# A decoder block on one core: batch 1's context projections ahead of batch 0's second norm, and two row-score steps ahead of batch 1's tail

## The chip, the cores and the metric

One core of one Trainium2 chip runs the whole kernel as a single launch. The metric is device time in microseconds (us). Five engines work at once, each through its own list of instructions in order: TensorE (PE), VectorE (DVE), ScalarE (ACT), GpSimd (POOL) and SyncE (SP), which here only issues DMAs. They meet through semaphores: an instruction that finishes adds to one, and a `wait_ge` holds an engine's list until the count is reached.

## The reference

A pre-norm decoder layer on x of shape (2, 256, 128), in fp32, with a context of shape (2, 512, 128):

```
x = x + attn(layernorm(x))            # 8 heads of 16, 2 key/value heads, causal window of 32, a sink in the denominator
x = x + xattn(layernorm(x), ctx)      # 16 heads of 8, 512 context keys: softmax(q k / sqrt 8) v, then Wo
x = x + ffn(layernorm(x))             # router softmax over 8 experts, top 2, gated expert of width 256
```

The cross attention is where the change lies: `kp = ctx @ Wk.T` and `vp = ctx @ Wv.T` for each of the two batches, `qp = layernorm(x1) @ Wq.T`, scores for 16 heads x 256 queries x 512 keys, a softmax over the keys and the product with the values.

## The kernel before

The kernel is written by hand, engine by engine, in one block; the order of the calls in each engine's function is the order of its instructions. It has four stages.

**First attention.** Each batch's 256 rows are normalised on DVE (with one power on POOL for the reciprocal root), turned on PE (`turn`), projected (`queries1`, `keys1`, `values1`), scored against the window (`scores1`), exponentiated on ACT (`softmax1`), turned on DVE (`turn_p`), multiplied with the values on PE (`outputs1(t)` for tiles t = 0 to 3, two tiles a batch), normalised on DVE (`outputs1(b)`), turned and projected on PE (`turn_outputs1`, `project1`), and added to x (`residual1`, which also takes the moments of the second norm). The last steps of batch 1 are its tail.

**Context projections.** `context_keys(b)` (line 881) makes the 128 x 512 keys of batch b in PSUM bank 4, `context_values(b)` (line 889) its values. Keys are kept as three bf16 terms: ACT writes the highest (`key_highs`), the rest is taken by `key_mids0` and two DVE subtractions for batch 0, and by `keys_out1` on ACT and `split_keys1` on POOL (lines 342 to 346) for batch 1. SP then stacks them by DMA: `stack_keys(b)` issues 8 DMAs of 128 KB (line 256) from `kparts` to `kst`, `stack_queries` 8 of 64 KB a batch (line 265) from `qparts` to `qst`.

**Cross attention as a loop of steps g.** 32 steps, 16 a batch. In each, PE makes row scores of one head pair and 128 queries (`row_head`, line 967), DVE takes their maxima over 512 keys (`row_maxima`, line 749). Four steps make a unit u. When a unit's maxima are there, POOL splits them into bf16 terms (`split_max`), PE turns them (`single("maxima", u)`, line 920), ACT copies them (line 469) and SP writes them by DMA into the query stack (`stack_maxima`, line 271). The transposed scores (`key_heads`, line 983) follow 9 steps behind the row scores and need that DMA (`d_nm`) at the first step of each unit; ACT exponentiates them (line 453) and PE multiplies with the values 2 steps later (`weighted_values`, line 1010). The second norm's turn of batch 1 (`xn2`) stands at step 4, its query projection (`q2`) at step 5, the maxima of unit u at step 4u + 6. All these single items share PSUM bank 7 (`M7`), in the order of the list `USES`, through the semaphore `m7_read`.

**Experts.** From step 33 on, 32 chunks of gate and up projections (lines 1025, 1028), activations, down projections (line 1044) and their weighted sum on DVE (line 741).

In the kernel before, batch 1's keys are projected at step 1 and its values at step 4. Row step 0 stands ahead of `turn_outputs1(1)` on PE and its maxima ahead of `residual1(1)` on DVE; row step 1 stands inside the loop. PE's front of the loop reads:

```
            turn_outputs1(0)
            project1(0)
            context_values(0)
            single("xn2", 0)
            single("q2", 0)
            outputs1(2)
            outputs1(3)
```

and SP's list of DMAs after the input loads:

```
            stack_keys(0)
            stack_queries(0, range(NPAIR))
            stack_maxima(0)
            stack_keys(1)
            stack_maxima(1)
            stack_queries(1, range(0, 4))
            stack_maxima(2)
```

Of the kernel before, what the change touches and what calls it, by code (L numbers as in the profile page):

```python
# [22 lines left out]
P = 128  # L23
B, S, D = 2, 256, 128
# [3 lines left out]
NKT = SK // P  # L28
H1, KV, HD1, WIN = 8, 2, 16, 32
H2, HD2 = 16, 8  # L30
# [39 lines left out]
def build(nc, x, ctxT, pack1, pack2, maskc, gu, dn, db, out):  # L70
# [5 lines left out]
    with ExitStack() as ctx:  # L76
# [133 lines left out]
        BACKGROUND = {4: ("xn2", 1), 5: ("q2", 1), 28: ("o2T", 0), 29: ("y2", 0), 32: ("xn3", 0), 33: ("router", 0), 36: ("cwT", 0), 37: ("bias", 0)}  # L210
        KEYS1_STEP, VALUES1_STEP = 1, 4
        Y2_STEP, ROUTER_STEP = (g for g in sorted(BACKGROUND) if BACKGROUND[g][0] in ("y2", "router"))
# [19 lines left out]
        AV_BANK, OT_BANK, Y_BANK = (6, 7, 5, 6), (6, 5), (7, 6)  # L232
        Q_BANK, KE_BANK, KO_BANK, V_BANK, CTX_BANK = 7, (4, 5), (5, 6), (6, 5), 4
        s2_bank = lambda g: 2 - 2 * (g % 2)
        XNT_BANK = (6, 3)
        M7 = 7
# [4 lines left out]
        def _(sp):  # L241
# [7 lines left out]

            def stack_keys(b):  # L250
                sp.wait_ge(ones_ready, 1)
                sp.wait_ge(khi_ready, b + 1)
                sp.wait_ge(kmid_ready, b + 1)
                sp.wait_ge(kparts_ready, b + 1)
                for pair in range(NPAIR):
                    sp.dma_start(kst[:, pair, b * SK:(b + 1) * SK],  # L256
                                 kparts[2 * pair * HD2:2 * (pair + 1) * HD2, :, b * SK:(b + 1) * SK]).then_inc(d_kst[b * QUADS + pair // 2], 16)
# [14 lines left out]

            stack_keys(0)
            stack_queries(0, range(NPAIR))
            stack_maxima(0)
            stack_keys(1)
            stack_maxima(1)
            stack_queries(1, range(0, 4))
            stack_maxima(2)
            stack_queries(1, range(4, NPAIR))  # L280
            for u in range(3, UNITS):
# [34 lines left out]
        def _(pool):  # L316
# [20 lines left out]
            def split_keys1():  # L337

                cols = slice(SK, 2 * SK)
                pool.wait_ge(khi_ready, B)  # L340
                pool.wait_ge(k32_ready, 1)
                nc.gpsimd.tensor_tensor(kres1, k32, kparts[:, 1, cols], ALU.subtract).then_inc(ksplit, 1)
                pool.wait_ge(ksplit, 1)
                nc.gpsimd.tensor_copy(kparts[:, 4:6, cols], kres1.unsqueeze(1).to_broadcast([P, 2, SK])).then_inc(kmid_ready, 1)
                pool.wait_ge(kmid_ready, B)
                nc.gpsimd.tensor_tensor(kparts[:, 0, cols], kres1, kparts[:, 4, cols], ALU.subtract).then_inc(kparts_ready, 1)

            for k, (n, b) in enumerate(((1, 0), (1, 1), (2, 0), (2, 1))):

                if k == 2:  # L350
                    split_max(pool, 0)
                    split_keys1()
                    for u in range(1, UNITS - 1):
                        split_max(pool, u)
                if k == 3:
                    split_max(pool, UNITS - 1)
                    for chunk in range(Y2_CHUNK):
                        gate_times_up(pool, chunk)
                pool.wait_ge(var_ready, B + 1 + k)
                nc.gpsimd.tensor_tensor(rstd[:, n, 2 * b:2 * b + 2], veps[:, n, 2 * b:2 * b + 2], mhalf[:, 0:2], ALU.pow).then_inc(rstd_ready, 1)  # L360
# [5 lines left out]
        def _(act):  # L366
# [36 lines left out]
            def context_values(b):  # L403

                act.wait_ge(v2_ps, b + 1)
                act.wait_ge(vaug_ones, 1)
                nc.scalar.activation(vaug[:, NKT * b:NKT * (b + 1), :, 0:HD2],
                                     psb(CTX_BANK).rearrange("p (t h d) -> p t h d", t=NKT, d=HD2), ACT.Copy).then_inc(vaug_ready, 1)

# [29 lines left out]
            outputs1(0)  # L439
            context_values(0)  # L440
            single("xn2", 0)
            softmax1(1)
            single("q2", 0)
            outputs1(1)

# [38 lines left out]
            for g in range(LAST + 1):  # L484
# [7 lines left out]
                for kind, k in uses_at(g):  # L492
                    if kind not in ("maxima", "outputs"):
                        single(kind, k)
                if g == KEYS1_STEP:
                    key_highs(1)
                    keys_out1()
                if g == VALUES1_STEP:
                    context_values(1)
                if g in chunk_at:  # L500
# [8 lines left out]
        def _(dve):  # L509
# [110 lines left out]
            turn_p(0)  # L620
            values1(1)
            turn_p(1)
# [4 lines left out]
            dve.wait_ge(kmid_ready, 1)  # L627
            nc.vector.tensor_tensor(kparts[:, 0, 0:SK], kres0, kparts[:, 4, 0:SK], ALU.subtract).then_inc(kparts_ready, 1)
            maxima1(1)
            residual1(0)  # L630
# [120 lines left out]
            outputs1(1)  # L751
            row_maxima(0)
            for g in range(LAST + 1):
                if 1 <= g < STEPS:
                    row_maxima(g)
# [29 lines left out]
        def _(pe):  # L785
            mm = nc.tensor.matmul
            cols = lambda b: slice(b * S, (b + 1) * S)

            def turn(b):
                for t in range(2 * b, 2 * b + 2):  # L790
                    pe.wait_ge(xn_ready, t + 1)
                    last = nc.tensor.transpose(ps[:, XNT_BANK[b], t % 2 * P:(t % 2 + 1) * P], xn[:, 0, t, :], identf)
                last.then_inc(xnT_ps, 1)
# [26 lines left out]
            def scores1(b):  # L820
# [5 lines left out]
                if b:  # L826
                    pe.wait_ge(sub_ready, 2 * b)
                else:
                    pe.wait_ge(xnT_ready, B)
                for r in range(PAIRS1):  # L830
# [10 lines left out]
            def outputs1(t):  # L841
# [6 lines left out]
                if t == 1:  # L848
                    pe.wait_ge(q1_ready, B)
                if t == 3:  # L850
                    pe.wait_ge(oT1_ready, 1)
# [31 lines left out]
            def context_values(b):  # L883
                if b == 0:
                    pe.wait_ge(kres_ready, 1)
                else:
                    pe.wait_ge(k32_ready, 1)
                for k in range(NKT * b, NKT * (b + 1)):
                    last = mm(ps[:, CTX_BANK, (k % NKT) * P:(k % NKT + 1) * P], ctx_sb[:, k * P:(k + 1) * P], xcol("wv"), start=True, stop=True)
                last.then_inc(v2_ps, 1)  # L890
# [10 lines left out]
            keys1(1)  # L901
            values1(1)
            outputs1(0)
            outputs1(1)
            scores1(1)

# [36 lines left out]
            project1(0)  # L943
            context_values(0)
            single("xn2", 0)
            single("q2", 0)
# [24 lines left out]
            def key_heads(g, k):  # L971
# [7 lines left out]
                else:  # L979
                    pe.wait_ge(x1_ready, B)  # L980
                    pe.wait_ge(vaug_ready, B)
                for j in range(2):
# [4 lines left out]
            def scores(g):  # L987

                rows, keys = 1 <= g < STEPS, LAG2 <= g < STEPS + LAG2
                if keys and (g - LAG2) % 4 == 0:  # L990
# [63 lines left out]

            row_waits(0)
            row_head(0, 0)
            row_head(0, 1)
            turn_outputs1(1)
            project1(1)
            for g in range(LAST + 1):  # L1060
# [6 lines left out]
                for kind, k in uses_at(g):  # L1067
                    if kind != "maxima":
                        single(kind, k)
                if g == KEYS1_STEP:  # L1070
                    context_keys(1)
                if g == VALUES1_STEP:
                    context_values(1)
                if g == FFN_FROM:
# [46 lines left out]
```

## Time and profile before

| | |
|---|---|
| median of 3 runs | 156.4 us (156.32 to 157.08) |
| the profiled execution's own time | 156.57 us |
| its span, first to last instruction | 154.8 us |
| mean granted TensorE clock | 0.923 |
| busy: PE, DVE, ACT, POOL | 127.3, 119.7, 80.3, 44.0 us |
| chain that ended last: PE, DVE, ACT, issue, DMA, SPq | 49, 28, 7, 5, 4, 4% |

Times in the trace count from the span's start. Batch 0's first attention ends at about 25 us, the loop of steps begins at 34 us, the transposed scores at 52 us, the experts at about 90 us. A granted clock of 1.00 is 2.4 GHz and one of 0.50 is 1.2 GHz. Idle time of an engine is shown in brackets in front of the instruction that it waited for, with what released it. The timelines merge neighbouring instructions of a line: "x8" is eight of them, and the duration is of all of them together.

### The profile page before, as it was taken

The page shows a single profiled execution, that of the slowest core. Times are in us where ns is not written, and L with a number is a line of the kernel's source. Part 1 is how long each engine was busy: PE and PEld are TensorE (multiplying, and loading weights), DVE is VectorE, ACT ScalarE, POOL GpSimd, SP SyncE. Part 2 cuts the span into 40 slices and gives each one's busy share as a digit, 9 for nine tenths or more (in the row PEclk, how much of TensorE's full clock was granted, in tenths as well). Part 3 has the DMA queues.
Part 4 walks back from the last instruction along what each step waited for, and adds up shares of the span by engine and source line. Part 5 has one row for each costly group of instructions (what it writes and reads, how often), then busy time and mean ns, then how long its engine had stood idle before and what let it go on. Part 6 is the DMA issues. An engine that isn't in the chain of part 4 may idle for free.

```text
span 154.8 us, 3154 instructions
## 1 busy us (share of the span) xinstructions
PE 127.3 (82%) x1108; PEld 78.1 (50%) x1108; DVE 119.7 (77%) x303; ACT 80.3 (52%) x176; POOL 44.0 (28%) x85
## 2 busy tenths in 40 slices
PE   0188894586793798999998997999999998799962
PEld 0055563344170333434444353545778796588861
DVE  6544697856967987989999668656589998999983
ACT  3022722600523377879887876787453653564610
POOL 8260001000163220210221211433344652454530
PEclk9999999855559569999999999999999999999999
DMA  5999205835000574400000000000000000010001
GB/s 141 320 381 329 62 0 93 175 62 83 0 4 0 111 166 71 74 7 4 4 4 0 6 4 4 0 0 4 2 2 0 0 4 0 0 34 2 0 4 34
DMA packets 8256, 8.49 MB, mean 55 GB/s; under 512 B 809, under 2 KB 6321, under 8 KB 8241
## 3 DMA queue, kind: packets, MB, share of 16 engines
q1 hardware_dynamic: 7952, 7.47, 19.7%
q10 hardware_dynamic: 288, 0.82, 1.7%
q8 instruction: 9, 0.15, 0.4%
q14 instruction: 7, 0.05, 0.1%
HBM read 4.75 MB, written 0.26 MB: 32 GB/s over the span
## 4 chain that ended last, share of the span: by engine, by line
PE 49%; DVE 28%; ACT 7%; issue 5%; DMA 4%; SPq 4%; POOL 1%; DVEq 0%; ACTq 0%; POOLq 0%
PE ps L1010 9%; PE ps L967 6%; PE ps L1025 5%; PE ps L983 5%; PE ps L1044 4%; PE ps L1028 4%; DVE big L730 4%; SPq L256 4%; DVE big L711 3%; DVE xbo L741 3%; DVE m L749 3%; PE ps L857 3%; DMA xs<-x 3%; PE ps L881 2%; DMA qst<-nmp 2%
## 5 line engine op out<-in xcount | busy, mean ns | idle before, releaser
L749 DVE TENSOR_REDUCE m<-ps 128x2 f32<-128x1024 f32 x32 | 38.4, 1222 | 5.3 <-PE ps L967 4.8
L453 ACT ACTIVATE pT<-ps 128x512 f32<-128x512 f32 x64 | 34.7, 597 | 8.5 <-PE ps L983 8.3
L313 POOL TENSOR_TENSOR big<-big 128x256 f32<-128x256 f32 x32 | 25.0, 782 | 33.3 <-DVE big L714 33.3
L967 PE MATMUL ps<-kst,qst 64*128 64x512 bf16 x64 | 20.7, 452 | 3.6 <-DVE m L749 2.7
L1025 PE MATMUL ps<-xnT,wexp 128*128 128x256 f32 x64 | 20.2, 398 | 1.7 <-DVE big L711 1.7
L983 PE MATMUL ps<-qst,kst 64*128 64x256 bf16 x128 | 20.8, 286 | 0.9 <-ACT pT L453 0.8
L1010 PE MATMUL ps<-pT,vaug 128*32 128x256 f32 x256 | 20.9, 399 | 0.0
L478 ACT ACTIVATE big<-ps,bup 128x256 f32<-128x256 f32 x32 | 15.0, 469 | 10.6 <-PE ps L1028 10.3
L482 ACT ACTIVATE big<-big 128x256 f32<-128x256 f32 x32 | 13.2, 414 | 11.6 <-DVE big L711 11.0
L1028 PE MATMUL ps<-xnT,wexp 128*128 128x256 f32 x64 | 19.0, 379 | 0.0
L1044 PE MATMUL ps<-wexp,big 128*128 128x128 f32 x128 | 17.1, 279 | 1.3 <-DVE xbo L741 1.3
L1044 PEld LDWEIGHTS ps<-wexp,big 128*128 128x128 f32 x128 | 15.9, 191 | 3.6 <-issue 1.7
L711 DVE TENSOR_SCALAR big<-ps,w 128x256 f32<-128x256 f32 x32 | 15.2, 475 | 2.1 <-PE ps L1025 1.9
L730 DVE SCALAR_TENSOR_TENSOR big<-big 128x256 f32<-128x256 f32 x32 | 13.9, 433 | 0.2
L714 DVE TENSOR_SCALAR big<-big 128x256 f32<-128x256 f32 x32 | 9.7, 303 | 5.3 <-ACT big L478 5.2
L1028 PEld LDWEIGHTS ps<-xnT,wexp 128*128 128x128 f32 x64 | 12.2, 190 | 1.6
L967 PEld LDWEIGHTS ps<-kst,qst 64*128 64x128 bf16 x64 | 5.4, 98 | 14.9 <-issue 10.9
L1025 PEld LDWEIGHTS ps<-xnT,wexp 128*128 128x128 f32 x64 | 10.0, 190 | 4.5 <-DVE big L711 2.5
L360 POOL TENSOR_TENSOR rstd<-veps,mhalf 128x2 f32<-128x2 f32 x4 | 2.8, 698 | 32.5 <-DVE veps L528 32.5
L299 POOL CAST nmq<-m 128x8 bf16<-128x8 f32 x8 | 1.5, 192 | 32.3 <-DVE m L749 32.3
L741 DVE SCALAR_TENSOR_TENSOR xbo<-ps,cwh,xbo 128x128 f32<-128x128 f32 x32 | 9.6, 340 | 1.0 <-PE ps L1044 1.0
L983 PEld LDWEIGHTS ps<-qst,kst 64*128 64x128 bf16 x128 | 6.7, 96 | 6.8 <-ACT pT L453 5.3
(128 smaller groups left out, 155.1 us busy)
## 6 DMA issues: line engine op xcount, KB each, us to landing
wexp<-gu SPq DMA_DIRECT2D x1, 2048.0 KB, 11.5
kst<-kparts SPq DMA_DIRECT2D x16, 128.0 KB, 3.2
qst<-qparts SPq DMA_DIRECT2D x16, 64.0 KB, 2.4
ctx_sb<-ctxT ACTq DMA_DIRECT2D x1, 512.0 KB, 5.0
w<-pack SPq DMA_DIRECT2D x1, 412.0 KB, 5.6
w<-pack ACTq DMA_DIRECT2D x1, 290.0 KB, 3.7
xs<-x SPq DMA_DIRECT2D x2, 128.0 KB, 4.5
out<-xbo SPq DMA_DIRECT2D x2, 128.0 KB, 1.9
```

Source lines behind the costliest of these rows:

```text
L313: nc.gpsimd.tensor_tensor(gu3[:, n % 2, :], g1[:, n % 2, :], u3[:, n % 2, :], ALU.mult).then_inc(gu3_ready, 1)
L453: nc.scalar.activation(pT2[:, g % RING, 1 - k:4:2, :], psb(4 + k).rearrange("p (j q) -> p j q", j=2), ACT.Exp, scale=float(HD2) ** -0.5).t ...
L478: nc.scalar.activation(u1[:, n % 2, :], ps[:, 2 + n % 2, 0:S], ACT.Identity, bias=bias_u).then_inc(u1_ready, 1)
L711: nc.vector.tensor_scalar(g1[:, n % 2, :], ps[:, n % 2, 0:S], bias_g, 7.0, ALU.add, ALU.min).then_inc(g1_ready, 1)
L730: nc.vector.scalar_tensor_tensor(act_sb[:, m % AHEAD, c, :], th[:, n % 2, :], 1.0, gu3[:, n % 2, :], ALU.add, ALU.mult).then_inc(act_ready, 1)
L749: nc.vector.tensor_reduce(m2[:, qt, 2 * pair:2 * pair + 2], ps[:, s2_bank(g):s2_bank(g) + 2, :], AX.X, ALU.max, negate=True).then_inc(m2_r ...
L967: last = mm(psb(s2_bank(g) + s), qst[half, pair, b, qt * P:(qt + 1) * P], kst[half, pair, b * SK:(b + 1) * SK], start=True, stop=True)
L983: last = mm(ps[:, 4 + k, j * S:(j + 1) * S], kst[half, 2 * quad + j, k0:k0 + P], qst[half, 2 * quad + j, b, :], start=True, stop=True)
L1010: last = mm(ps[32 * k:32 * k + 32, 6, 0:S], vaug[:, b * NKT + step, 4 * quad + k, :], pT2[:, g % RING, k, :], start=(step == 0), stop=(ste ...
L1025: mm(ps[:, n % 2, 0:S], gu_sb[:, e, c * P:(c + 1) * P], xnT[:, 2, b * S:(b + 1) * S], start=True, stop=True).then_inc(g_ps, 1)
L1028: mm(ps[:, 2 + n % 2, 0:S], gu_sb[:, e, FI + c * P:FI + (c + 1) * P], xnT[:, 2, b * S:(b + 1) * S], start=True, stop=True).then_inc(u_ps, 1)
L1044: last = mm(ps[:, 4 + m % 2, j * D:(j + 1) * D], act_sb[:, m % AHEAD, c, j * P:(j + 1) * P], dn_sb[:, e, c, :], start=(c == 0), stop=(c == ...
```

## The change

- **PE**: `context_values(1)` and `context_keys(1)` move from steps 4 and 1 to right behind `context_values(0)`, ahead of `single("xn2", 0)`. The values of batch 1 get a bank of their own (5, `CV_BANK`). `values1(1)` moves from ahead of `outputs1(0)` to behind `outputs1(1)`. `turn(1)` writes bank 7 instead of bank 3 and waits for `q1_ready`; `scores1(0)` therefore needs no `xnT_ready` of batch 1. Row steps 0 and 1 both stand ahead of `turn_outputs1(1)`.
- **ACT**: the copies follow: `context_values(1)` behind `context_values(0)`, `key_highs(1)` and `keys_out1` behind `single("q2", 0)`.
- **DVE**: `values1(1)` moves behind the last key subtraction of batch 0; `row_maxima(0)` and `(1)` stand ahead of `residual1(1)`.
- **POOL**: `split_keys1` moves ahead of batch 1's power of the second norm, and waits for `on1_ready` of both batches; `split_max(0)` follows them.
- **SP**: the first four key DMAs of batch 1 move ahead of `stack_maxima(0)`; the other four and the first four query DMAs of batch 1 stand between `stack_maxima(0)` and `stack_maxima(1)`, and the last four query DMAs ahead of `stack_maxima(2)`.

The diff, without the definitions that only follow from it:

```diff
-        KEYS1_STEP, VALUES1_STEP = 1, 4
-        Q_BANK, KE_BANK, KO_BANK, V_BANK, CTX_BANK = 7, (4, 5), (5, 6), (6, 5), 4
+        Q_BANK, KE_BANK, KO_BANK, V_BANK, CTX_BANK, CV_BANK = 7, (4, 5), (5, 6), (6, 5), 4, (4, 5)
-        XNT_BANK = (6, 3)
+        XNT_BANK = (6, 7)
...
-            stack_keys(0)
+            stack_keys(0, range(NPAIR))
             stack_queries(0, range(NPAIR))
+            stack_keys(1, range(0, 4))
             stack_maxima(0)
-            stack_keys(1)
+            stack_keys(1, range(4, NPAIR))
+            stack_queries(1, range(0, 4))
             stack_maxima(1)
-            stack_queries(1, range(0, 4))
+            stack_queries(1, range(4, NPAIR))
             stack_maxima(2)
-            stack_queries(1, range(4, NPAIR))
...
                 pool.wait_ge(k32_ready, 1)
+                pool.wait_ge(on1_ready, B)
...
+                if k == 1:
+                    split_keys1()
                 if k == 2:
-                    split_max(pool, 0)
-                    split_keys1()
-                    for u in range(1, UNITS - 1):
+                    for u in range(UNITS - 1):
                         split_max(pool, u)
...
             context_values(0)
+            context_values(1)
             single("xn2", 0)
             softmax1(1)
             single("q2", 0)
+            key_highs(1)
+            keys_out1()
             outputs1(1)
...
-            values1(1)
             turn_p(1)
...
             nc.vector.tensor_tensor(kparts[:, 0, 0:SK], kres0, kparts[:, 4, 0:SK], ALU.subtract).then_inc(kparts_ready, 1)
+            values1(1)
             maxima1(1)
...
             row_maxima(0)
+            row_maxima(1)
             for g in range(LAST + 1):
-                if 1 <= g < STEPS:
+                if 2 <= g < STEPS:
                     row_maxima(g)
...
             def turn(b):
+                if b:
+                    pe.wait_ge(q1_ready, 1)
...
                 if b:
                     pe.wait_ge(sub_ready, 2 * b)
-                else:
-                    pe.wait_ge(xnT_ready, B)
...
+                if t == 2:
+                    pe.wait_ge(vaug_ready, B)
...
-            values1(1)
             outputs1(0)
             outputs1(1)
+            values1(1)
             scores1(1)
...
             context_values(0)
+            context_values(1)
+            context_keys(1)
             single("xn2", 0)
...
-                    pe.wait_ge(vaug_ready, B)
+                    pe.wait_ge(k32_ready, 1)
...
-            row_waits(0)
-            row_head(0, 0)
-            row_head(0, 1)
+            for g in range(2):
+                row_waits(g)
+                row_head(g, 0)
+                row_head(g, 1)
             turn_outputs1(1)
             project1(1)
...
-                if g == KEYS1_STEP:
-                    context_keys(1)
-                if g == VALUES1_STEP:
-                    context_values(1)
```

## Rows read from the trace of the kernel before

**Rows 1.** Busy time by stretch, 60 to 70 us; then PEclk, DMA share, GB/s.
```profile
60.00:70.00 10.00, 10.00 (x109) 4.18 (x108) 9.28 (x12) 8.57 (x19) 1.58 (x8) 1.00 0.24 41
```

**Rows 2.** The timeline of PE around the wait for unit 1's maxima.
```profile
55.64 1.08 PE L1010 MATMUL ps<-pT,vaug 128*32 128x256 f32 x8
...
58.79 0.39 PE L967 MATMUL ps<-kst,qst 64*128 64x512 bf16 x1 [0.92 <-DMA qst<-nmp]
...
60.75 0.64 PE L1010 MATMUL ps<-pT,vaug 128*32 128x256 f32 x8
```

**Rows 3.** The chain that ended last, 24 to 60 us: start, us, what.
```profile
24.71 0.43 DVE x L607
...
26.97 0.61 DVE xn L534 x2
...
27.72 0.42 PE ps L915 x2
...
32.11 1.98 PE ps L857 x32
...
38.50 2.00 PE ps L881 x2
...
43.69 1.71 PE ps L889 x8
...
48.28 0.44 DVE qparts L646
...
49.48 0.58 SPq L271
...
55.37 0.60 SPq L256
...
56.01 2.73 DMA qst<-nmp
```

**Rows 4.** The timeline of DVE, from batch 1's residual on.
```profile
37.99 0.42 DVE L607 TENSOR_TENSOR x<-ps,xbo 128x256 f32<-128x256 f32 x1 [1.34 <-PE ps L871]
...
41.09 3.48 DVE L749 TENSOR_REDUCE m<-ps 128x2 f32<-128x1024 f32 x3
45.98 1.23 DVE L749 TENSOR_REDUCE m<-ps 128x2 f32<-128x1024 f32 x1 [1.41 <-PE ps L967]
```

**Rows 5.** PE busy time by stretch, PEclk, DMA share, GB/s.
```profile
24.00:30.00 6.00, 2.61 (x20) 0.96 0.71 139
...
43.20:46.50 3.30, 3.30 (x14) 0.50 0.02 5
...
53.40:56.80 3.40, 3.40 (x22) 0.50 0.78 164
```

**Rows 6.** The page's 40 slices, 3.87 us each: granted clock in tenths.
```profile
PEclk9999999855559569999999999999999999999999
```

**Rows 7.** The timeline of PE, first attention.
```profile
12.31 0.63 PE L831 MATMUL ps<-msk 128*128 128x256 bf16 x4 [0.56 <-ACT xnT L372]
...
13.87 1.12 PE L881 MATMUL ps<-ctx_sb,w 128*128 128x512 f32 x2
...
18.16 1.08 PE L817 MATMUL ps<-w,xnT 128*128 128x32 f32 x8 [0.36 <-ACT kpad L376]
19.17 2.15 PE L857 MATMUL ps<-big,v 32*32 32x128 f32 x64
...
24.31 1.06 PE L889 MATMUL ps<-w,ctx_sb 128*128 128x128 f32 x8
```

**Rows 8.** The timeline of SP: DMA issues.
```profile
31.57 5.03 SPq L265 DMA_DIRECT2D qst<-qparts  x8
```

**Rows 9.** DMA issues by tile: count, KB each, median us to landing.
```profile
qst<-qparts SPq DMA_DIRECT2D x16, 64.0 KB, 2.4
...
qst<-nmp SPq DMA_DIRECT2D x8, 16.0 KB, 1.8
```

**Rows 10.** The timeline of POOL: the first of three key splits.
```profile
44.48 1.16 POOL L342 TENSOR_TENSOR big<-big,kparts 128x512 f32<-128x512 f32 x1
```

More of the change, by code:

```diff
@@ L248, in _, with stack_keys @@
             sp.dma_start(db_sb[:, :], db).then_inc(d_dn, 16)
-            def stack_keys(b):
+            def stack_keys(b, pairs):
                 sp.wait_ge(ones_ready, 1)
@@ L254, in stack_keys @@
                 sp.wait_ge(kparts_ready, b + 1)
-                for pair in range(NPAIR):
+                for pair in pairs:
                     sp.dma_start(kst[:, pair, b * SK:(b + 1) * SK],
@@ L407, in context_values @@
                 nc.scalar.activation(vaug[:, NKT * b:NKT * (b + 1), :, 0:HD2],
-                                     psb(CTX_BANK).rearrange("p (t h d) -> p t h d", t=NKT, d=HD2), ACT.Copy).then_inc(vaug_ready, 1)
+                                     psb(CV_BANK[b]).rearrange("p (t h d) -> p t h d", t=NKT, d=HD2), ACT.Copy).then_inc(vaug_ready, 1)
             def outputs1(b):
@@ L494, in _ @@
                         single(kind, k)
-                if g == KEYS1_STEP:
-                    key_highs(1)
-                    keys_out1()
-                if g == VALUES1_STEP:
-                    context_values(1)
                 if g in chunk_at:
@@ L886, in context_values @@
                 else:
-                    pe.wait_ge(k32_ready, 1)
+                    pe.wait_ge(v1_ready, B)
                 for k in range(NKT * b, NKT * (b + 1)):
-                    last = mm(ps[:, CTX_BANK, (k % NKT) * P:(k % NKT + 1) * P], ctx_sb[:, k * P:(k + 1) * P], xcol("wv"), start=True, stop=True)
+                    last = mm(ps[:, CV_BANK[b], (k % NKT) * P:(k % NKT + 1) * P], ctx_sb[:, k * P:(k + 1) * P], xcol("wv"), start=True, stop=True)
                 last.then_inc(v2_ps, 1)
@@ L987, in scores @@
             def scores(g):
-                rows, keys = 1 <= g < STEPS, LAG2 <= g < STEPS + LAG2
+                rows, keys = 2 <= g < STEPS, LAG2 <= g < STEPS + LAG2
                 if keys and (g - LAG2) % 4 == 0:
@@ L1069, in _ @@
                         single(kind, k)
-                if g == KEYS1_STEP:
-                    context_keys(1)
-                if g == VALUES1_STEP:
-                    context_values(1)
                 if g == FFN_FROM:
```

## The prediction

> **What bounds the kernel now.** I first read the page's table of busy time and its slices, then the chain that ended last, in order of time, and then the timelines of the engines around each place where the chain changes engine. From 60 us on PE is busy 10.00 of 10 us at the full clock, with DVE at 9.28 [rows 1]; nothing there waits for a DMA, so whatever the stage before 60 us gives up arrives at the end unshortened, and whatever is won inside the loop's cover is worth nothing. The change must therefore be judged by one instant: the start of step 13, the first step that needs unit 1's maxima, at 58.79 us, for which PE sat idle 0.92 us [rows 2].
>
> Back from there the chain is: the DMA of unit 1's maxima (56.01, landing 2.73 us later), behind eight key DMAs on SP's queue (the last at 55.37 for 0.60), behind unit 0's maxima at 49.48, behind the query split of batch 1 on DVE that ends at 48.72 [rows 3]. That split comes after row maxima 5, which started 1.41 us late because PE was not there with its scores [rows 4]. PE was late because batch 1's context keys (2.00 us) and values (1.71 us) stood in its list at 38.50 and 43.69 [rows 3], at a granted clock of 0.50 [rows 5], the level of most of 31 to 58 us [rows 6]. In front of all that is batch 1's tail: residual at 37.99, 1.34 us after DVE had gone idle, waiting for the projection on PE [rows 4], behind the attention product of tile 3, which took 1.98 us at 32.11 [rows 3].
>
> **The change part by part**, in the profile's own time (156.57 us, span 154.8; 0.17 above the median of 156.4). I round to 0.05.
>
> *First attention.* The first scores need no longer wait for ACT's copy of batch 1's rows, a wait of 0.56 us [rows 7]; PE must still turn them, and the odd keys come at about 11.9, so some 0.35 of it goes. `values1(1)` (1.08 us) changes places with the product of tiles 0 and 1 (2.15 us) [rows 7]; PE's sum is the same, DVE gets tile 1's turn and the key residue about 1 us sooner, and what then binds is the second scores on PE, at about 21.35, as before (19.17 + 2.15). DVE had been late for them (it read them at 23.3 instead of about 22.95), so batch 0's residual comes at 24.4 instead of 24.71 [rows 3]. Gain 0.3. The new wait of `turn(1)` for `q1_ready` costs nothing: that copy is done when `keys1(0)` still runs on PE, and if not, its bound is one 256-column copy, 0.4 us.
>
> *The inserted projections.* Behind `context_values(0)`, PE had nothing until the turn of batch 0's second norm at 27.72: it started the values at 24.31 for 1.06 us [rows 3, 7], so it was free for 2.35 us. Into this go values of batch 1 (1.06 us by the same row) and keys (1.12 us, the row at 13.87 at the same speed) [rows 7]; 24.35 + 1.06 + 1.06 + 1.12 = 27.6, while the norm is now ready at 24.4 + 2.87 (residual to end of normalise, 24.71 to 27.58) [rows 3] = 27.25. So the turn comes at 27.6, still 0.1 to 0.2 ahead of before. ACT's copy of the added values fits into its idle time of that stretch; its two key copies stand behind `q2` of batch 0, where ACT waits over 5 us for batch 1's tail. If the clock were low here the two would cost 2.00 + 1.71 instead of 2.2: 1.5 to 1.8 more, uncovered.
>
> *The clock in batch 1's product.* Between 24 and 30 PE is busy 2.61 of 6 us and the clock is on its way down, to 0.50 until 46.5 [rows 5]. With 2.2 us more work there the stretch is about 80% busy, and I take it that the clock holds until tile 3's product (32 matmuls) has run, some 31.95 to 33.0: 1.07 us as half of the 2.15 [rows 7], instead of 1.98. The bounds are 0 and 0.9 us; I take the gain because it reads 0.96 on average over a stretch with only 2.61 us of work [rows 5], so that it fell only near its end.
>
> *Rows 0 and 1 ahead of the tail.* Query stacking starts at 31.4 instead of 31.57; each of the eight issues takes 0.63 us [rows 8] and lands 2.4 us later [rows 9], so row steps 0 and 1 find their data at 33.8 and 34.45. PE is then at the second pair until 35.0, and batch 1's `turn_outputs1` behind it, ready at 34.1 by DVE, waits 0.9 us: this gives back most of the faster product. Turn, copy and projection take 2.4 us before (35.57 to 37.96) and about 2.0 at the mixed clock: residual at 37.0 instead of 37.99. DVE covers the wait with maxima 0 and 1. With the clock low it is 37.7.
>
> *To row maxima 2.* Nothing now covers POOL's power: residual + 2.87 = 39.9, against 41.09 [rows 4]: gain 1.2 (low clock: 0.5). POOL's key split (three operations of about 1.15 us [rows 10]) starts behind `on1` at 34.1 and ends at 37.6, before the power is wanted at 38.5; at the low clock 38.7 against 39.2. It has 0.5 us of slack; beyond that each us of it delays normalise and all maxima queued behind it on DVE one for one.
>
> *Steps 2 to 6.* Maxima 2 to 4 take 3.48 us and maxima 5 another 1.2, without the 1.41 us of waiting, since the 3.7 us of projections have left PE [rows 3, 4]: 44.6. The query split takes 1.5 (47.2 to 48.72): 46.1, gain 2.6. PE's `q2` at the low clock is ready by 44.3, just ahead.
>
> *SP.* Unit 0's maxima are issued at 46.9 instead of 49.48. Unit 1's were issued 6.53 us later, behind eight key DMAs (5.8 us). Now four of these (2.9) and four query DMAs (4 x 0.63 = 2.5) stand there [rows 3, 8]: 0.4 less, so 53.0. The four key DMAs that are moved ahead wait for POOL at 37.6 and are out by 40.5, in SP's idle time. Landing is 1.8 (the median) to 2.73 (behind eight key DMAs) [rows 3, 9]: 54.8 to 55.7.
>
> *Step 13.* PE alone would have reached it at 57.87 (58.79 less 0.92) [rows 2] and now does 2.6 earlier, at 55.3. The later of the two is 55.3 to 55.7, against 58.79: 3.1 to 3.5, middle 3.3. The remaining query DMAs of batch 1 leave SP before 58, well ahead of step 16.
>
> Sum: 156.57 - 3.3 = 153.3. With the low clock in tile 3 it is about 154.0; against the median it would be 0.2 lower, which I leave out.
>
> Of TensorE's clock, the low level stands in steps 9 to 12 as before: PE is fully busy from 53.4 to 56.8 at 0.50 and gets the full clock at its end [rows 5], 4.9 us after step 9 began. The Trainium skill ("TensorE: Matmul & The Clock Gate", Part 1: The HAM clock gate) says that the throttled clock is the default and sustained activity releases it. That speaks against the change: the projections leave a stretch (38 to 46) whose activity helped to raise the clock at 46.5, and by the rule PE enters step 9 no warmer. The trace agrees that activity raised it and that it was lost again before step 9: the slices read 9 once, between 46 and 50, and then 5 [rows 6].
>
> **The rivals.**
> *A. The inserted projections run uncovered*, at the low clock, or as long as their slower rows: +1.7 us on the turn of `xn2(0)`, and tile 3 keeps its 1.98 us. Then the gain is 3.3 - 0.7 - 1.7 = 0.9 to 1.5: 155.1 to 155.7. Against it: the 0.96 of 24 to 30, in a stretch with less work [rows 5].
> *B. It doesn't reach the end*: the loop's pace from step 13 on is DVE's, at 9.28 of 10, or SP's query DMAs delay a unit: 155.9 to 157.2. Against it is PE's 10.00 of 10 [rows 1].
> *C. Slower: the clock stays low into the steady loop.* Rows-only steps keep PE less than half busy from 38 to 49. A value product takes 1.08 us at the low clock and 0.64 at the full one [rows 2], and the scores of a step about 0.3 more, so each step costs about 0.75 more. The low clock decides when it lasts over 4 steps longer than now, to about 62 us; at 6 steps it is 156.57 - 3.3 + 4.5 = 157.8. For it: 3.30 of 3.30 us busy at 0.50 before the first rise [rows 5]. Against it: every fully busy stretch ended in a rise.
> *D. More*: the clock also holds through the tail, and the maxima DMA lands in 1.8: 3.8 to 4.6, 152.0 to 152.8.
>
> **How the numbers follow.** Forecast, 152.8 to 154.7 (both clocks of tile 3, both landings): 0.60. A 0.17, B 0.10, C 0.06, D 0.07. The likeliest is 153.3. The range takes in D and most of A: 152.0 to 155.4. A measurement of this kernel can tell about 0.5%, 0.8 us, from no change; faster is the forecast, D and most of A (0.83), same is the rest of A and most of B (0.10), slower is C and a little of B (0.07).
>
> **What would show it.** Right: in the changed profile lines 889 and 881 run between 24.3 and 27.7 at clock 1.00; `xn2(0)` at 27.5 to 27.7; tile 3's product (line 857, the last 32) takes about 1.1 us; row maxima 2 start at 39.9, the wait of 1.41 us is gone, line 271's first issue is at 46.9 and its second at 53.0; step 13 starts near 55.5; from 60 us PE is again 10 of 10. Wrong: a granted clock below 1 before 28 (A), a start of step 13 that is 3 us earlier but an end that is not (B), or 0.50 beyond 60 us (C).

## The result and the profile after

The changed kernel takes 153.59 us (median of 4 runs, 153.06 to 153.83) against 156.51 us (median of 4, 156.32 to 157.08): 2.9 us less, and inside the range. The ratio, formed from undisturbed runs of both kernels, is 0.9866 with an interval of 0.982 to 0.991. That is nearer to 1 than the ratio of the two medians (0.981) and would be 2.1 us, so the gain is sure in sign and 2.1 to 2.9 us in size. The profiled execution took 153.06 us, with a span of 151.2 us against 154.8.

| | before | after |
|---|---|---|
| span | 154.8 | 151.2 |
| mean granted clock | 0.923 | 0.955 |
| busy: PE, DVE, ACT, POOL | 127.3, 119.7, 80.3, 44.0 | 123.3, 119.8, 80.3, 44.0 |
| chain: PE, DVE, ACT, issue, POOL, DMA, SPq | 49, 28, 7, 5, 1, 4, 4% | 50, 31, 5, 5, 4, 2, none |
| start of step 13 | 58.79 | 54.97 |
| from there to the end | 96.0 | 96.2 |

The last two lines carry the result: all of the gain is there when step 13 starts, and what follows takes as long as before. 0.26 us of it is chance, as the first turn on PE started at 6.78 instead of 7.04, before anything that was changed. The profile of the kernel before that the table uses is also not its best execution: a second one, further down, has step 13 at 57.42.

PE's timeline of the changed kernel, from the inserted projections to batch 1's tail, and at step 13 (start, us; in brackets idle time and who ended it), answers to [rows 7] and to the tile 3 row of [rows 3]:

```profile
24.33 1.95 PE L891 MATMUL ps<-w,ctx_sb 128*128 128x128 f32 x16
26.12 1.08 PE L883 MATMUL ps<-ctx_sb,w 128*128 128x512 f32 x2
27.55 0.41 PE L917 MATMUL ps<-w,xn 128*128 128x128 f32 x2 [0.35 <-DVE xn L533]
...
31.94 1.08 PE L859 MATMUL ps<-big,v 32*32 32x128 f32 x32 [1.17 <-DVE big L584]
33.90 0.39 PE L971 MATMUL ps<-kst,qst 64*128 64x512 bf16 x2 [0.88 <-issue]
34.46 0.39 PE L971 MATMUL ps<-kst,qst 64*128 64x512 bf16 x2 [0.17 <-DMA qst<-qparts]
34.78 0.44 PE L866 MATMUL ps<-w,on 128*128 128x128 f32 x2
...
54.40 0.64 PE L1014 MATMUL ps<-pT,vaug 128*32 128x256 f32 x8
54.97 0.39 PE L971 MATMUL ps<-kst,qst 64*128 64x512 bf16 x1
```

Both projections of batch 1 run at the full clock in PE's former idle time, and PE still waits 0.35 us for the norm, which is turned at 27.55. Tile 3's product takes 1.08 us. The second row pair waits 0.17 us for its query DMA, and the tail's turn follows at 34.78. Step 13 starts at 54.97 right behind step 12's value product, with no wait.

PE's busy time and granted clock in stretches of the changed kernel, against [rows 1] and [rows 5]. The first three lines are of PE alone; the last one has the columns of [rows 1]:

```profile
24.00:30.00 6.00, 4.61 (x38) 1.00 0.81 143
...
38.00:40.00 2.00, 0.00 (x0) 1.00 0.20 27
40.00:42.00 2.00, 1.13 (x4) 0.55 0.85 161
```

```profile
60.00:70.00 10.00, 10.00 (x112) 4.11 (x107) 9.17 (x10) 8.98 (x20) 1.18 (x6) 1.00 0.02 6
```

The clock fell at 40.2, after two microseconds in which PE did nothing, instead of at 29.5, and was back at 53.9; from 60 us on PE is busy all the time, as before.

DVE's timeline from batch 1's residual on, against [rows 4]:

```profile
36.68 0.41 DVE L606 TENSOR_TENSOR x<-ps,xbo 128x256 f32<-128x256 f32 x1
...
38.99 0.60 DVE L533 TENSOR_SCALAR xn<-x,mv,rstd 128x128 f32<-128x128 f32 x2 [0.80 <-POOL rstd L361]
39.51 4.61 DVE L748 TENSOR_REDUCE m<-ps 128x2 f32<-128x1024 f32 x4
44.25 0.42 DVE L642 TENSOR_TENSOR big<-ps,qparts 128x256 f32<-128x256 f32 x1
44.70 0.43 DVE L643 CAST qparts<-big 128x512 bf16<-128x512 f32 x1
45.17 0.43 DVE L645 TENSOR_TENSOR qparts<-big,qparts 128x256 bf16<-128x256 f32 x1
46.62 3.49 DVE L748 TENSOR_REDUCE m<-ps 128x2 f32<-128x1024 f32 x3 [1.03 <-PE ps L971]
```

Maxima 2 to 5 are one group of 4.61 us; the wait of 1.41 us is gone. POOL's and SP's timelines of the changed kernel, the latter against [rows 8]:

```profile
34.67 1.16 POOL L343 TENSOR_TENSOR big<-big,kparts 128x512 f32<-128x512 f32 x1 [7.90 <-DVE on L599]
...
37.01 1.15 POOL L347 TENSOR_TENSOR kparts<-big,kparts 128x512 bf16<-128x512 f32 x1
38.26 0.69 POOL L361 TENSOR_TENSOR rstd<-veps,mhalf 128x2 f32<-128x2 f32 x1
```

```profile
38.25 2.72 SPq L255 DMA_DIRECT2D kst<-kparts  x4
46.48 0.58 SPq L270 DMA_DIRECT2D qst<-nmp  x1
47.22 2.76 SPq L255 DMA_DIRECT2D kst<-kparts  x4
50.13 2.74 SPq L264 DMA_DIRECT2D qst<-qparts  x4
52.92 0.60 SPq L270 DMA_DIRECT2D qst<-nmp  x1
```

POOL's power starts 0.1 us behind the key split: there is no slack left. SP issues unit 1's maxima 6.44 us behind unit 0's; they land 1.98 us later, at 54.90, just before PE gets to step 13.

### The profile page after: what moved, and what is told of

Read it like the earlier page. It is cut to its first block, busy times and chain, and to the rows that moved or that the text cites. A ratio compares the mean times of both kernels' runs of the same rounds, so it can differ in the third digit from the quotient of the medians.

```text
span 151.2 us, 3157 instructions
## 1 busy us (share of the span) xinstructions
PE 123.3 (81%) x1108; PEld 75.6 (50%) x1108; DVE 119.8 (79%) x303; ACT 80.3 (53%) x176; POOL 44.0 (29%) x85
## 4 chain that ended last, share of the span: by engine, by line
PE 50%; DVE 31%; issue 5%; ACT 5%; POOL 4%; DMA 2%; DVEq 0%; POOLq 0%; ACTq 0%
PE ps L1014 10%; PE ps L971 7%; PE ps L987 6%; PE ps L1029 5%; DVE m L748 5%; PE ps L1048 4%; PE ps L1032 4%; DVE big L729 4%; DVE big L710 3%; DVE xbo L740 3%; DMA xs<-x 2%; PE ps L859 2%; DVE xn L533 2%; ACT big L482 2%; DVE big L713 1%
## 5 line engine op out<-in xcount | busy, mean ns | idle before, releaser
L1014 PEld LDWEIGHTS ps<-pT,vaug 128*32 128x32 f32 x256 | 5.1, 108 | 7.2 <-issue 5.4
```

The costliest lines, as they stand in the source:

```text
L1014: last = mm(ps[32 * k:32 * k + 32, 6, 0:S], vaug[:, b * NKT + step, 4 * quad + k, :], pT2[:, g % RING, k, :], start=(step == 0), stop=(ste ...
```

## The experiments

Times are medians. The change's neighbours ran on three chips, with 6 to 12 runs each; compare them with the changed kernel's 153.3 to 153.6.

**The changed kernel again**, on the chip of the next three.

> The changed kernel once more, as the base for its neighbours on this chip. All theories: 153.0 to 153.9, 2.7 to 3.4 us below the kernel before.

153.32 us (152.55 to 153.83), ratio 0.986 (0.977 to 0.996). The kernel before, run beside it, spread far more: 11 of its 23 runs took 153.90 to 156.21 us, with a median of 155.45, the other 12 took 156.30 to 161.89. In this profile of the changed kernel the clock fell at 34.0 us rather than 40.2. Two rows of DVE show what that costs:

```profile
37.63 0.42 DVE L606 TENSOR_TENSOR x<-ps,xbo 128x256 f32<-128x256 f32 x1 [0.55 <-PE ps L873]
...
40.38 4.61 DVE L748 TENSOR_REDUCE m<-ps 128x2 f32<-128x1024 f32 x4
```

The tail's projection is late by 0.55 us, and maxima 2 start 0.87 us later than in the first profile (0.19 of it was there when the inserted projections began, at 24.52 instead of 24.33, ahead of the clock's fall). Step 13 starts at 55.76. The time of this profile is 153.83, that of the first 153.06: one kernel, and the moment at which the clock falls makes up most of the difference.

**The projections back in the loop.**

```diff
             context_values(0)
-            context_values(1)
-            context_keys(1)
             single("xn2", 0)
...
+                if g == 1:
+                    context_keys(1)
+                if g == 4:
+                    context_values(1)
```

with ACT's copies at the same steps, POOL's split behind `split_max(0)` and SP's order of before. So this run undoes three things at once: the place of the projections, that of POOL's split, and SP's order.

> The changed kernel with one part undone: batch 1's context keys and values back at steps 1 and 4, with the POOL and SP order that goes with them. Theory (the projections are the main part: 1.4 us of waiting of row maxima 5, the clock in tile 3's product, 0.4 us of SP): it gives back 2.2 to 2.8 us, so 155.5 to 156.4, clock 0.50 from about 29.5, tile 3's product 1.9 to 2.0 us, step 13 at 57.9 to 58.5. Rival (the two row steps and the first attention's order carry the gain): it gives back under 1.2 us, under 154.8.

155.33 us (154.89 to 155.97): 2.0 us given back by the medians, a little under what was expected. The ratio to the kernel before is 1.000 (0.996 to 1.004), so that by the ratios nothing is left of the gain, and by the medians a third. Tile 3's product takes 1.93 us again, and step 13 starts at 58.13. But maxima 2 to 5 stayed one group of 4.61 us, from 40.77: no wait of 1.41 us. The clock was at 0.50 from 30.5 to 40.7, back at 1.00 until 47.5 and low again until 57.8, and PE's busy time and timeline show batch 1's values at the full clock, in 1.06 us instead of the 1.71 of [rows 3], with PE in time for row step 5:

```profile
42.00:44.00 2.00, 1.86 (x14) 1.00 0.00 0
```

```profile
32.13 1.93 PE L858 MATMUL ps<-big,v 32*32 32x128 f32 x32 [0.81 <-DVE big L585]
...
42.74 1.06 PE L890 MATMUL ps<-w,ctx_sb 128*128 128x128 f32 x8
43.73 0.39 PE L968 MATMUL ps<-kst,qst 64*128 64x512 bf16 x2
```

The time goes elsewhere, as DVE's and POOL's timelines of this kernel show:

```profile
45.30 0.42 DVE L643 TENSOR_TENSOR big<-ps,qparts 128x256 f32<-128x256 f32 x1
45.75 0.95 DVE L644 CAST qparts<-big 128x512 bf16<-128x512 f32 x1
46.74 1.26 DVE L646 TENSOR_TENSOR qparts<-big,qparts 128x256 bf16<-128x256 f32 x1
```

```profile
44.17 1.16 POOL L342 TENSOR_TENSOR big<-big,kparts 128x512 f32<-128x512 f32 x1
45.39 1.04 POOL L344 CAST kparts<-big 128x1024 bf16<-128x1024 f32 x1
46.51 1.21 POOL L346 TENSOR_TENSOR kparts<-big,kparts 128x512 bf16<-128x512 f32 x1
```

The cast and the last subtraction of the query split take 0.95 and 1.26 us instead of 0.43 and 0.43, each while one of POOL's key split operations runs: 1.35 us on the chain. Each ends 0.28 us behind the POOL operation beside it (46.70 behind 46.42, 47.99 behind 47.71). The first subtraction, one of whose inputs lies in PSUM, kept its 0.42 us although POOL's cast had begun. Batch 1's keys come so late in this kernel that their split on POOL meets the query split on DVE.

**SyncE's order of before.**

```diff
-            stack_keys(1, range(0, 4))
             stack_maxima(0)
-            stack_keys(1, range(4, NPAIR))
-            stack_queries(1, range(0, 4))
+            stack_keys(1, range(NPAIR))
             stack_maxima(1)
-            stack_queries(1, range(4, NPAIR))
+            stack_queries(1, range(0, 4))
             stack_maxima(2)
+            stack_queries(1, range(4, NPAIR))
```

> The changed kernel with SyncE's order of before. Theory: unit 1's maxima are issued 6.5 us behind unit 0's instead of 6.45, and land in 2.7 instead of 2.0 us behind eight key DMAs, so step 13 waits: it starts 0.6 to 1.0 us later, 154.1 to 154.7. Rival (SP's order is worth nothing, since PE would not have been ready): within 0.2 us of the changed kernel.

153.86 us against 153.32 on the same chip: 0.5 slower, between the two expectations (the single runs of the two kernels overlap, 152.64 to 154.87 here). Unit 0's maxima left at 47.24 and unit 1's at 53.80, 6.56 us apart where the changed kernel's second profile has 6.35, and the latter took 2.6 us to land instead of 2.0, behind eight key DMAs. Step 13 started at 56.61 against 55.76. PE did not wait for the DMA, which had landed at 56.42: at a clock that came back at 57.6 instead of 54.5, PE was 0.2 us later still. With the clock of the changed kernel's second profile, step 13 would have waited for the DMA until 56.42, 0.66 later than 55.76; that is an estimate from these times and was not measured. So the profile has two causes side by side, and the medians bound the order's worth at about 0.5 us.

**Row step 1 back inside the loop.**

```diff
-            for g in range(2):
-                row_waits(g)
-                row_head(g, 0)
-                row_head(g, 1)
+            row_waits(0)
+            row_head(0, 0)
+            row_head(0, 1)
             turn_outputs1(1)
```

and `row_maxima(1)` behind `residual1(1)`.

> The changed kernel with row step 1 back inside the loop on PE and DVE. Theory: turn_outputs1(1) no longer waits for the second query DMA (0.3 us on PE at 34.5), but maxima 1 come between residual and normalise and cost 1.2 us less the 0.8 us of POOL's power that they cover: 0.1 to 0.4 us slower than the changed kernel, 153.7 to 154.0. Rival (row 1 ahead carries its full maximum time): 1.0 to 1.3 us slower, 154.6 to 154.9.

153.68 us (152.70 to 153.85), 0.36 slower by the medians, within the spread. In its profile the residual came at 37.23, 0.4 earlier than in the changed kernel's second profile, maxima 1 took 38.58 to 39.8 in the place of POOL's power, and maxima 2 started at 40.22 against 40.38. Placing row 1 early neither wins nor loses anything that shows; the rival's 1.0 to 1.3 us did not come.

**Work in the gap, nothing moved.** The kernel before, with matmuls of the two projections' forms and no reader.

```diff
             context_values(0)
+            pe.wait_ge(v1_ready, B)
+            for k in range(NKT):
+                mm(ps[:, 5, k * P:(k + 1) * P], ctx_sb[:, k * P:(k + 1) * P], xcol("wv"), start=True, stop=True)
+            mm(psb(5), xcol("wk"), ctx_sb[:, 0:SK], start=True, stop=True)
             single("xn2", 0)
```

> The kernel before, with nothing moved: ten more matmuls of the forms of lines 889 and 881 behind context_values(0), into bank 5, whose result nobody reads. They take the place in which the change puts batch 1's projections. Theory of the clock (TensorE's low clock in tile 3's product came from PE's idle time ahead of it): the granted clock stays 1.00 until 32 or later, tile 3's product takes 1.1 instead of 1.98 us, and the kernel is 0.3 to 0.9 us faster although it does more work. Rival (the clock falls anyway, the two products are where they were): 1.98 us again and no change or 0.1 us slower.

155.61 us (six runs, 154.66 to 156.91 and one of 163.38; ratio 1.002, 0.994 to 1.010): not told from no change. The clock fell at 30.1 in this profile and was back at 33.5; tile 3's product took 1.64 us, and residual and maxima 2 came 0.83 and 0.84 us earlier than in [rows 4]. From 40.3 to 47.1 us the clock was full, and the wait of 1.41 us was gone here too. Of the 2.25 us won by then, 1.35 were lost in the query split, whose cast and subtraction took 0.95 and 1.26 us, as in the run with the projections in the loop; step 13 started at 57.78, 1.0 earlier than in [rows 2]. So added work is no sure way to keep the clock: PE was busy 4.38 of the 6 us from 24 to 30 here and 4.61 in the changed kernel, and one lost the clock at 30.1 and the other did not. And in the kernel before two costs take each other's place: at the low clock the projections hold up row step 5, at the full clock the query split comes soon enough to meet POOL's key split.

**The kernel before again**, for a second profile.

> The kernel before, for a second profile on another chip. Theory: POOL's key split (44.5 to 48 in the first profile) and DVE's query split of batch 1 (47.3 to 48.7) lie side by side, so an execution whose tile 3 product gets the high clock brings the query split into the key split and loses what it won: DVE's cast of the query split takes 0.95 and its last subtraction 1.26 us instead of 0.45 and 0.43, and the time is 154.5 to 155.8 instead of 156.4. Rival: the same timeline as the first profile, 156.3.

The profiled execution took 155.21 us, 1.4 less than the first one's 156.57; a second execution took 158.46. PE's timeline:

```profile
28.14 1.22 PE L917 MATMUL ps<-xnT,w 128*128 128x256 f32 x2 [0.47 <-ACT xnT L421]
29.41 1.93 PE L857 MATMUL ps<-big,v 32*32 32x128 f32 x32
31.84 1.08 PE L857 MATMUL ps<-big,v 32*32 32x128 f32 x32 [0.50 <-DVE big L585]
```

The clock fell at 27.9 here and was back at 31.3, before tile 3, whose product took 1.08 us. The query split's cast took 0.60 us instead of 0.45: half of the theory, a slight meeting with POOL's split (43.16 to 46.65), since the clock was at 0.50 from 34.7 to 44.9 and row maxima 5 waited 1.40 us. The cast ended 0.28 us behind POOL's last operation, as in the run with the projections in the loop. Step 13 started at 57.42 after a wait of 0.96 us for the same DMA as in [rows 2]. The gain of 0.9 us in tile 3 is therefore not the change's alone: the kernel before has it in some executions.

**POOL's split behind the power.**

```diff
-                if k == 1:
-                    split_keys1()
                 if k == 2:
+                    split_keys1()
                     for u in range(UNITS - 1):
                         split_max(pool, u)
```

> The changed kernel with POOL's key split behind batch 1's power instead of ahead of it. The profile of the changed kernel has the split end at 38.16, where the power could have started at 38.18. Theory (the split just hides): no change within 0.2 us; the key DMAs leave at 42.5 to 45.5, still ahead of unit 0's maxima at 46.5. Rival (it holds up the power): 0.3 us or more faster.

155.54 us (154.36 to 156.40), 2 us slower: both theories missed. The profile is of the shortest of the six runs. DVE's and POOL's timelines of this kernel:

```profile
38.37 2.26 DVE L532 TENSOR_SCALAR xn<-x,mv,rstd 128x128 f32<-128x128 f32 x2 [0.81 <-POOL rstd L360]
40.56 4.60 DVE L747 TENSOR_REDUCE m<-ps 128x2 f32<-128x1024 f32 x4
```

```profile
38.30 1.15 POOL L343 TENSOR_TENSOR big<-big,kparts 128x512 f32<-128x512 f32 x1
39.52 1.04 POOL L345 CAST kparts<-big 128x1024 bf16<-128x1024 f32 x1
40.63 1.15 POOL L347 TENSOR_TENSOR kparts<-big,kparts 128x512 bf16<-128x512 f32 x1
```

Two normalise operations, 0.60 us elsewhere, take 2.26 us. They are over 0.08 us behind the end of POOL's second operation (40.63 and 40.55), and maxima 2 wait for them. The maxima then run beside POOL's third operation at their usual 1.15 us each. The clock, low from 35.7 to 56.2, is the other part: step 12 to step 13 took 1.65 us here and 1.11 in the changed kernel, and step 13 started at 56.55, 1.58 later.

**The same, with POOL waiting for the normalise.**

```diff
                 if k == 2:
+                    pool.wait_ge(xn_ready, NT + 4)
                     split_keys1()
```

> The kernel with the key split behind the power, with one wait more: the split also waits until batch 1's second norm is normalised. With the split behind the power alone, the two normalise operations of DVE took 2.26 us instead of 0.60 while POOL's split ran beside them. Theory (the two engines hold each other up when DVE's operation and POOL's both read and write the same memory side, key DMAs have slack): the normalise is back at 0.60 us, the split runs beside row maxima at no cost, and the time is the changed kernel's, 153.2 to 153.8, although the keys come another 1.3 us later. Rival (the late key DMAs cost the 2 us): 155.3 or more.

153.84 us (12 runs, 152.72 to 155.17): back near the changed kernel's level, 0.2 to 0.5 us above it, though the keys come 1.3 us later still. The rows of DVE and POOL:

```profile
38.99 0.60 DVE L533 TENSOR_SCALAR xn<-x,mv,rstd 128x128 f32<-128x128 f32 x2 [0.80 <-POOL rstd L361]
39.50 4.61 DVE L748 TENSOR_REDUCE m<-ps 128x2 f32<-128x1024 f32 x4
```

```profile
39.67 1.15 POOL L343 TENSOR_TENSOR big<-big,kparts 128x512 f32<-128x512 f32 x1 [0.72 <-DVE xn L533]
...
42.00 1.15 POOL L347 TENSOR_TENSOR kparts<-big,kparts 128x512 bf16<-128x512 f32 x1
```

The split ran from 39.67 to 43.15 beside the maxima, and neither was slower. That settles the cause of most of the 2 us: the meeting of POOL's operations with DVE's normalise, not the late keys. Of the latter a little is seen: four query DMAs took 3.65 us to issue instead of 2.74, unit 1's maxima left at 53.83, and PE waited 0.89 us for them.

**The first attention's order undone.**

```diff
-        XNT_BANK = (6, 7)
+        XNT_BANK = (6, 3)
...
             keys1(1)
+            values1(1)
             outputs1(0)
             outputs1(1)
-            values1(1)
             scores1(1)
```

with the waits and DVE's order that belong to it.

> The changed kernel with the first attention's order undone: turn(1) into bank 3, the wait of the first scores for batch 1's copy, values1(1) ahead of the products on PE and ahead of tile 1's turn on DVE. Theory: batch 0's residual comes 0.2 to 0.4 us later and all behind it, 153.5 to 154.0. Rival (the new order is hidden by DVE's queue): within 0.1 us of the changed kernel.

153.85 us (12 runs, 153.03 to 155.27 and two of 159.31 and 159.44; ratio 0.994, 0.989 to 1.000). The median of the ten is 153.70, 0.1 to 0.4 above the changed kernel elsewhere and within the spread. In the profile residual and maxima 2 stood at 36.67 and 39.50, within 0.01 us of the changed kernel's 36.68 and 39.51. SP's first key DMA left at 23.31 instead of 22.66. Step 13, however, started 0.86 later, and the profiled run took 153.66 instead of 153.06:

```profile
54.82 1.08 PE L1014 MATMUL ps<-pT,vaug 128*32 128x256 f32 x8
55.83 0.39 PE L971 MATMUL ps<-kst,qst 64*128 64x512 bf16 x1
```

Step 12 stands at 53.85, as in the changed kernel (53.86), but it ran at the low clock, which ended at 55.9 instead of 53.9. So this part's worth was not shown, and two profiles that agree up to step 12 can differ by 0.9 us through the clock alone.

**Unit 1's maxima ahead of the query DMAs.**

```diff
             stack_keys(1, range(4, NPAIR))
-            stack_queries(1, range(0, 4))
             stack_maxima(1)
-            stack_queries(1, range(4, NPAIR))
+            stack_queries(1, range(NPAIR))
             stack_maxima(2)
```

> The changed kernel with batch 1's first four query DMAs behind unit 1's maxima on SyncE. Unit 1's maxima are issued 2.5 to 2.7 us earlier. Theory (in the changed kernel step 13 is bound by PE as well as by this DMA, within 0.1 us): no more than 0.2 us faster. Rival (the DMA is the bound): 0.4 us or more faster.

153.62 us (153.06 to 153.99): no change. Unit 1's maxima left at 51.26 instead of 52.92, and maxima 6 (46.66), step 12 (53.90) and step 13 (55.02, with no wait) stood where they were: PE was the bound.

**The clock kept up.** The changed kernel with unread matmuls in PE's idle time.

```diff
                 scores(g)
+                if g == 3:
+                    pe.wait_ge(k32_ready, 1)
+                for _ in range({3: 5, 6: 0, 7: 1, 8: 1}.get(g, 0)):
+                    mm(ps[:, CTX_BANK, 0:S], xcol("wk"), ctx_sb[:, 0:S], start=True, stop=True)
```

and two more behind `q2` at step 5.

> The changed kernel with nine more matmuls pairs of 256 columns into bank 4, which nobody reads, in PE's idle time of steps 3, 5, 7 and 8. Theory (from 40 us to 53.9 PE runs at the low clock for want of work, and this costs): the clock stays 1.00 through steps 3 to 12, row maxima 6 wait 0.7 instead of 1.03 us, steps 9 to 12 are shorter, but step 13 still waits for the maxima DMA: 0.3 to 0.7 us faster. Rival (these steps are DVE's, the clock costs nothing there): no change, or slower by what the added matmuls delay.

153.43 us (152.17 to 153.88): no gain that can be told from the spread, where 0.3 to 0.7 us was expected. The clock fell at 34.2 and was 1.00 from 41 us on. PE's timeline:

```profile
53.24 0.49 PE L987 MATMUL ps<-qst,kst 64*128 64x256 bf16 x3
...
55.51 0.39 PE L971 MATMUL ps<-kst,qst 64*128 64x512 bf16 x1 [1.09 <-DMA qst<-nmp]
```

Step 12 is done earlier, but step 13 waits 1.09 us for unit 1's maxima, issued at 53.50. Maxima 2 had started at 40.40 here, 0.89 later than in the first profile of the changed kernel, since the clock fell early; that delays unit 1's maxima as well. Against the changed kernel's second profile, whose clock fell as early, step 13 came 0.25 us sooner (55.51, 55.76). The two last experiments each take away one of two bounds that stand side by side.

**Both together**: the diffs of the last two.

> The changed kernel with both: the unread matmuls that keep the clock up, and batch 1's query DMAs behind unit 1's maxima. With the matmuls alone, step 13 waited 1.09 us for the maxima DMA and started at 55.5; with the DMAs alone PE was the bound. Theory: step 13 starts at 54.3 to 54.6, 0.8 to 1.2 us faster than the changed kernel, 152.3 to 152.9. Rival (DVE's row maxima set the pace of steps 9 to 13): no more than 0.3 us faster.

152.11 us, the lowest median of all. But the six runs are two groups, three of 150.99 to 151.15 and three of 153.07 to 153.26, and no run lies near the median between them: three of the executions are 2.2 to 2.5 us under the changed kernel's 153.3 to 153.6, the other three within 0.4 us of it. The ratio to the kernel before is 0.984 (0.967 to 1.001), which alone does not tell it from no change, and the changed kernel was not run beside it. The profile, one of the three at 151, shows the mechanism: unit 1's maxima leave at 50.12, and step 13 follows step 12 with no wait, at 53.11. That is over 1.2 us sooner than expected, and maxima 2 had started 1.2 us sooner than in the run with the matmuls alone (39.16 instead of 40.40), since the clock fell at 35.9 and was back at 39.3:

```profile
52.54 0.64 PE L1013 MATMUL ps<-pT,vaug 128*32 128x256 f32 x8
53.11 0.39 PE L970 MATMUL ps<-kst,qst 64*128 64x512 bf16 x1
```

The mean clock was 0.986 to 0.989 in the three runs at 151 and 0.977 in the others; why this makes 2 us was not traced.

In all fourteen profiles the instant that was taken as the judge held: from the start of step 13 to the end of the span it is 96.0 to 96.5 us.

## Why the prediction was right, and where it was not

- **The judge** (step 13, then an unshortened rest): right. 55.3 to 55.7 was forecast, 54.97 came, and 55.76 in the second profile; the rest kept its length.
- **The size**: 3.3 us was taken off the profile's 156.57 and 3.5 came (153.06). Against the second profile of the kernel before (155.21) the same execution is 2.15 us faster, and the ratio says 2.1. The forecast time of 153.3 hit 153.59; the forecast gain holds for that one execution of the kernel before.
- **First attention**: DVE's second scores at 22.98 and the residual of batch 0 at 24.53 instead of 24.71, where 24.4 was forecast. With 0.26 us of the earlier start in it, the 0.3 us of gain was not there. DVE had its scores 0.33 earlier, as said, but the residual then stood right behind PE's projection of batch 0, which began at 23.78 as it had before (23.76). Undoing this part moved nothing up to step 12.
- **The inserted projections**: right, with the turn at 27.55 (27.6 forecast) and no low clock.
- **The clock in tile 3's product**: 1.08 us, as taken, where the kernel before had 1.93 in the timeline and 1.98 in the chain. All ten profiles with the projections ahead of the norm have it; of the four without, one has 1.08, one 1.64 and two 1.93 to 1.98. The term of about 0.7 us is therefore no sure part of the gain: one of two profiles of the kernel before has it too. That the added work holds the clock was argued from the share of busy time; ten profiles fit it, and the kernel before with the same work added does not.
- **Rows 0 and 1 ahead of the tail**: the wait for the query DMA was as forecast, 34.46 for the second; residual 36.68 instead of 37.0, at a clock that held until 40.2 and not only until tile 3 was done, near 33. The second profile is the case that was assumed (tile 3 at 1.08, the clock lost at 34.0), and there the residual came at 37.63: the tail at the low clock was priced about 0.5 us too low, and that the first profile came out near the forecast is luck of its clock. The placing itself was worth 0.2 to 0.4 us at most.
- **POOL's key split**: the slack was mis-sized, 0.5 us forecast and 0.1 found. The larger miss is of kind: the prediction asked only when the split ends, not what runs on DVE beside it. Its place is worth 1.35 us against a query split and 1.66 us (2.26 less 0.60) against a normalise.
- **Steps 2 to 6**: the query split ended at 45.60, 0.5 sooner than forecast. The 1.41 us was credited whole to "since the 3.7 us of projections have left PE". That holds where the values run at the low clock (both profiles of the kernel before: 1.41 and 1.40). Where they ran at the full clock, in 1.06 us, they cost row step 5 nothing, but the query split met POOL and paid 1.35 us. The change takes away both, which the prediction did not see; that the size came out whichever of the two stood there is luck, since they are nearly the same.
- **SP**: 46.48 and 52.92 against 46.9 and 53.0; landing 2.0 us. The order's worth is 0.5 us by the medians, within the spread. PE (54.97) and this DMA (54.90) bound step 13 together, as the sum said (55.3 and 54.8 to 55.7).
- **The rivals**: D's clock through the tail did happen in the first profile, and step 13 came 3.82 us earlier, as D has it, 0.26 of it by the earlier start; but D's landing of 1.8 us did not come (1.98), and with the rest of the kernel 0.3 us longer the time of 153.06 stayed above D's 152.8. A did not happen, B neither (PE 10.00 of 10 from 60 us), nor C: the clock was back at 53.9, 4.8 us after step 9 began (49.12), as in the kernel before.

## What to carry to other kernels

Find the instant from which one engine is busy without a gap, and price a change by what it does to that instant; here the rest had the same length within 0.5 us in fourteen profiles. When work moves between engines' idle stretches, look at what DVE and POOL do against each other at that time, and not only at whether the queue has room. Where two bounds end together (here PE's low clock and a small DMA behind larger ones), removing either gave nothing, and both together about 2 us in half of the executions. And take more than one profile of the kernel before: here two of them differed by 1.4 us, which is half of the gain that was to be explained.

## What the runs showed of the hardware

DVE was held up by POOL, one whole operation at a time. Two fp32 normalise operations on DVE (memory to memory, 128x128) took 2.26 us beside POOL's, and 0.60 alone; a cast 0.95 instead of 0.43 and a subtraction with both inputs in memory 1.26 instead of 0.43. The end of DVE's operation followed the end of POOL's at a set distance, 0.28 us for the cast and the subtraction and 0.08 for the normalise, as if DVE had stood still until then. POOL's own operations kept their 1.15, 1.04 and 1.15 to 1.21 us. DVE's maxima, which read PSUM, kept theirs, and so did the split's first subtraction, with one input in PSUM (0.42 us). The Trainium skill ("SBUF — State Buffer", Who interferes with whom) says that the two engines share a port pair that one instruction holds to its end, that copies, casts and tensor_scalar can take it, that tensor_tensor meets POOL's reads when both inputs lie in SBUF, and that tensor_reduce never does. By that rule the normalise, the cast and the last subtraction wait for POOL's operation and the maxima do not, and the trace agrees in all four cases.

The granted clock is not a property of the kernel. The changed kernel lost it at 40.2 us in one execution and at 34.0 in another, and was 0.8 us slower in the second; the kernel before ran tile 3's product in 1.93 us in one profile and in 1.08 in the other.
